# Graph aggregation: one wait per gather, slots freed singly, a longer one-hot ring, and TensorE's step words read one step ahead

**Trace summary.** The page is one execution under the profiler, slowest core; times in us unless marked ns, Lnnn a source line. Parts: engine busy times, 40 slices in busy tenths (PEclk is TensorE's granted clock), DMA queues, the critical chain, the costliest instruction groups (busy, mean ns, idle before and its releaser), DMA issues. The chain is left out here.

```text
span 4081.4 us, 36733 instructions
## 1 busy us (share of the span) xinstructions
PE 2898.8 (71%) x9194; PEld 1446.8 (35%) x9195; DVE 2190.1 (54%) x3514; ACT 572.4 (14%) x968; POOL 1622.5 (40%) x1595
## 2 busy tenths in 40 slices
PE   6777817777776785199997797826778776448990
PEld 2334412222222453155553344412223222335660
DVE  5467685555554576723221414486555555685444
ACT  2000110000000562011111210011000000331110
POOL 0646106666664000044442165305666665002216
PEclk9988959889998886599998898968999999658995
DMA  4225306666664112046554536304666665143337
GB/s 149 65 67 104 112 14 176 173 173 176 183 178 139 50 74 97 0 112 155 137 150 99 133 84 136 102 0 137 179 180 182 177 178 163 57 151 107 124 113 235
DMA packets 330781, 512.31 MB, mean 126 GB/s; under 512 B 172499, under 2 KB 178115, under 8 KB 329999
## 3 DMA queue, kind: packets, MB, share of 16 engines
q0 software_dynamic: 113824, 311.79, 29.2%
q1 hardware_dynamic: 92975, 194.79, 13.7%
q10 hardware_dynamic: 123840, 3.94, 1.7%
HBM read 423.45 MB, written 86.92 MB: 125 GB/s over the span
## 5 line engine op out<-in xcount | busy, mean ns | idle before, releaser
L1012 PE MATMUL bank<-aggregate_zg,aggregate_onehot 128*128 x2112 | 1071.8, 651 | 384.1 <-issue 220.1
L956 POOL DMA_INDIRECT aggregate_zg<-z_rows,src_groups x940 | 890.8, 948 | 861.1 <-POOLq L2207 336.0
L997 DVE TENSOR_TENSOR aggregate_zg<-aggregate_zg,bank 128x1024 f32<-128x1024 f32 x470 | 573.7, 1221 | 616.2 <-DMA aggregate_zg<-z_rows,src_groups 596.3
L1012 PEld LDWEIGHTS bank<-aggregate_zg,aggregate_onehot 128*128 128x128 f32 x2112 | 401.1, 202 | 1053.6 <-issue 1051.4
L378 POOL DMA_INDIRECT front_d<-src_scores,src_chunks x320 | 323.5, 1011 | 264.7 <-DMA src_scores<-s_src 89.8
L1617 POOL DMA_INDIRECT exp_xg<-hn_rows,exp_gather_tok x64 | 72.0, 1125 | 535.9 <-DVE exp_gather_tok L1679 417.2
L676 PE MATMUL bank<-front_w,front_table 128*120 128x512 bf16 x960 | 251.1, 400 | 28.7 <-DVE front_w L553 28.7
L977 DVE TENSOR_TENSOR aggregate_onehot<-bank,columns 128x256 f32<-128x256 f32 x528 | 216.1, 418 | 53.6 <-PE bank L1012 35.6
L939 ACT COPY acc<-bank 128x512 f32<-128x512 f32 x60 | 35.2, 586 | 1394.7 <-PE bank L1012 837.4
L1761 PE MATMUL bank<-exp_w,exp_h_t 128*117 128x512 f32 x512 | 225.7, 595 | 0.7 <-ACT exp_h_t L1708 0.7
L1753 PE MATMUL bank<-exp_xg_t,exp_w 128*128 128x468 f32 x512 | 203.7, 556 | 0.7 <-ACT exp_xg_t L1697 0.7
(11 more groups left out here) (390 smaller groups left out, 3465.0 us busy)
## 6 DMA issues: line engine op xcount, KB each, us to landing
exp_w<-in_L_ffn_w SPq DMA_DIRECT2D x32, 1024.0 KB
slot_out<-exp_y SPq DMA_DIRECT2D x66, 256.0 KB
z_rows<-front_z SPq DMA_DIRECT2D x60, 256.0 KB
hn_rows<-fin_xn SPq DMA_DIRECT2D x20, 768.0 KB, 3.5
aggregate_zg<-z_rows,src_groups POOLq DMA_INDIRECT x940
front_early<-src_key SPq DMA_DIRECT2D x16, 640.0 KB
front_early<-src_tile SPq DMA_DIRECT2D x16, 640.0 KB
front_edge<-src_key SPq DMA_DIRECT2D x16, 640.0 KB
```

The lines of the kernel that those rows point to most:

```text
L956: pool.indirect_dma_start(zg[:, r, j, :], None, k.z_rows[:, :], bass.IndirectOffsetOnAxis(k.src_groups[:, n:n + 1], 0)).then_inc(gathered[ ...
L997: v.tensor_tensor(z, z, bcast_last(scales[:, at:at + J * H], DH), ALU.mult).then_inc(msg_ready, 1)
L1012: mm = nc.tensor.matmul(k.banks[:, bass.ds((x >> 8) & (OPEN - 1), 1), :].rearrange("p a n -> p (a n)"), onehot[:, n % RING, j, :], zg[:, b ...
```

**Timings so far.**

- Time, median of 3 runs: 4086.47 us (4069.29 to 4093.36)
- Profiled execution: its own time: 4083.08 us
- Span of its trace: 4081.4 us
- Granted TensorE clock, mean: 0.86 of full speed
- Busy: TensorE / VectorE / GpSimd / ScalarE: 71% / 54% / 40% / 14% of the span
- First and last gather issue over the two aggregations: 603.6 us, 3480.2 us
- Gathers of the aggregations: busy, idle before them: 890.8 us, 861.1 us (336.0 us of it ahead of the two stages)

**Computes.**

```python
# layer 0: 8 heads x 64
z = jnp.einsum('ni,hoi->nho', h, Wfc)
alpha = ex / denom[dst]
msg = alpha[:, :, None] * z[src]
out = jax.ops.segment_sum(msg, dst, num_segments=N)
# layer 1, the same sum
msg = h_src * alpha[:, :, None]
out = jnp.zeros((n, h_, d_), x.dtype).at[dst].add(msg)
```

**Change tried.** Freed slots are reported for every group instead of every second one, from the first group on. The first gather of a group (from the ninth group on) waits only for its slot; the second gather only for the landing of the third gather before it. The one-hots are made up to 22 steps ahead instead of 23, in a ring of 27 instead of 24. TensorE reads a step's word and splits it into registers between the two products of the step before, and it waits for the bank first, then for the one-hot, then for the group. To make room, a table of source indices is loaded only as far as it is used, and two score tables move into the stage that uses them.

```diff
-LOOK = NT - SLOTS + 1
-RING = LOOK + 1
+LOOK = NT - SLOTS
+RING = LOOK + 5
...
-                    sp.dma_start(k.src_chunks[:, :], I["src_chunks"]).then_inc(lists_loaded, 16)
+                    sp.dma_start(k.src_chunks[:, :], I["src_chunks"][:, G0 * J * CH:]).then_inc(lists_loaded, 16)
...
-                    if g >= SLOTS and g % 2 == 0:
-                        pool.wait_ge(slot_free, (g - SLOTS) // 2 + 1)
+                    if g >= SLOTS:
+                        pool.wait_ge(slot_free, g - SLOTS + 1)
                     for j in range(J):
                         n = g * J + j
-                        if n >= IN_FLIGHT:
+                        if n >= IN_FLIGHT and (j > 0 or g < SLOTS):
                             f, i = divmod(n - IN_FLIGHT, J)
                             pool.wait_ge(gathered[slot(f)][i], (f // SLOTS + 1) * 16)
...
-                for n in range(1, NGR - SLOTS + 1, 2):
+                for n in range(NGR - SLOTS):
                     sp.wait_ge(summed, sp.value_load(k.group_freed[0:1, n:n + 1], min_val=1, max_val=STEPS))
                     sp.sem_inc(slot_free, 1)
...
+                def word(n):
+                    x = pe.value_load(k.step_word[0:1, n:n + 1], min_val=WORD + 1, max_val=NT * WORD + NGR)
+                    group, tile = nc.snap(x & (WORD - 1), [mybir.EngineType.PE], min_val=1, max_val=NGR), nc.snap(x >> 8, [mybir.EngineType.PE], min_val=1, max_val=NT)
+                    return group, tile, nc.snap(x & (SLOTS - 1), [mybir.EngineType.PE]), nc.snap(tile & (OPEN - 1), [mybir.EngineType.PE])
+
+                group, tile, at, bank = word(0)
                 for n in range(STEPS):
-                    x = pe.value_load(k.step_word[0:1, n:n + 1], min_val=WORD + 1, max_val=NT * WORD + NGR)
+                    pe.wait_ge(zeroed, tile)
                     pe.wait_ge(onehot_ready, n + 1)
-                    pe.wait_ge(zeroed, x >> 8)
-                    pe.wait_ge(msg_ready, x & (WORD - 1))
+                    pe.wait_ge(msg_ready, group)
                     for j in range(J):
-                        mm = nc.tensor.matmul(k.banks[:, bass.ds((x >> 8) & (OPEN - 1), 1), :].rearrange("p a n -> p (a n)"), onehot[:, n % RING, j, :],
-                                              zg[:, bass.ds(x & (SLOTS - 1), 1), j, :].rearrange("p a n -> p (a n)"), start=False, stop=True, skip_group_check=True)
+                        mm = nc.tensor.matmul(k.banks[:, bass.ds(bank, 1), :].rearrange("p a n -> p (a n)"), onehot[:, n % RING, j, :],
+                                              zg[:, bass.ds(at, 1), j, :].rearrange("p a n -> p (a n)"), start=False, stop=True, skip_group_check=True)
+                        if j == 0 and n + 1 < STEPS:
+                            coming = word(n + 1)
                     mm.then_inc(summed, 1)
+                    group, tile, at, bank = coming
...
-        k.src_chunks = sb("src_chunks", [P, NG * J], I32)
+        k.src_chunks = sb("src_chunks", [P, GS * J * CH], I32)
...
-        k.s_src = sb("s_src", [P, NT, H], F32)
-        k.s_dst = sb("s_dst", [P, NT, H], F32)
```

More of the change, by code:

```diff
@@ L76 @@
 assert TBLK * 2 + GS == GC and all(len(a) == GC + GS for a in TURNS_AT) and HT * H <= P and HT * 2 == NT
-assert NT % TB == 0 and MT % TB == 0 and NT % CB == 0 and SLOTS % 2 == 0 and NGR < WORD and GP <= P and J == 2 and PQ * Q0 == CAP and NG >= NGR and P * CH * GC * J == EPAD
+assert NT % TB == 0 and MT % TB == 0 and NT % CB == 0 and NGR < WORD and GP <= P and J == 2 and PQ * Q0 == CAP and NG >= NGR and P * CH * GC * J == EPAD
 class Chain:
@@ L231, in front @@
         table = sb("table", [P, 3, NT, H], BF16)
+        s_src, s_dst_nodes = sb("s_src", [P, NT, H], F32), sb("s_dst", [P, NT, H], F32)
         room = d[:, KC * D:]
@@ L332, in _ @@
                 sp.wait_ge(s_copied, 2)
-                sp.dma_start(k.src_scores.rearrange("(t p) h -> p t h", p=P), k.s_src[:, :, :]).then_inc(s_stored, 16)
+                sp.dma_start(k.src_scores.rearrange("(t p) h -> p t h", p=P), s_src[:, :, :]).then_inc(s_stored, 16)
                 keys, tiles = (a.rearrange("(c f) -> c f", c=CH)[:, 0:S] for a in (k.src_key, k.src_tile))
@@ L373, in pick @@
                         for c in range(CH):
-                            n = ((G0 + i) * J + j) * CH + c
+                            n = (i * J + j) * CH + c
                             at = (i * J + j) * P + c * H
@@ L397, in _ @@
                     pool.indirect_dma_start(k.first_scores[:, :], bass.IndirectOffsetOnAxis(k.first_edge[:, n:n + 1], 0),
-                                            k.s_dst[:, n, :], None).then_inc(scattered, 16)
+                                            s_dst_nodes[:, n, :], None).then_inc(scattered, 16)
                 if layer == 1:
@@ L444, in _ @@
                 scores = k.ps[5][:, 0:NT * 2 * H].rearrange("p (t s h) -> p t s h", t=NT, s=2)
-                v.tensor_copy(k.s_src[:, :, :], scores[:, :, 0, :]).then_inc(s_copied, 1)
-                v.tensor_copy(k.s_dst[:, :, :], scores[:, :, 1, :]).then_inc(s_copied, 1)
+                v.tensor_copy(s_src[:, :, :], scores[:, :, 0, :]).then_inc(s_copied, 1)
+                v.tensor_copy(s_dst_nodes[:, :, :], scores[:, :, 1, :]).then_inc(s_copied, 1)
                 dve.wait_ge(s_copied, 2)
-                left = k.s_src[:, :, :]
+                left = s_src[:, :, :]
                 for part in range(3):
```

**Forecast.** The prediction took GpSimd's gather issue to bound both aggregations: 4086 us less 62 us for single waits and 45 us for slots freed singly gave about 3980 us, range 3910 to 4050 us.

**After the run.** New time over old: 1.0116, so slower.

The kernel with the change took 4126.1 us (median; 4095.64 to 4156.26). The kernel before took 4082.23 us beside it on the same chip, so the ratio is 1.0116, with a 95% interval of 1.0078 to 1.0154: the change is slower by 1.2%, about 44 us. The profiled execution took 4140.91 us, its span is 4138.8 us.

What follows compares the result with a forecast made beforehand.

Steps and rivals of the forecast that it cites:

- GpSimd sets the pace, TensorE mostly waits for data.: In both aggregations GpSimd's two gather issues per group set the pace, with 243 us of stall; TensorE mostly waits.
- The gap of 0.82 us against 0.30 is a fixed cost of a second wait; 62 us net.: At a pair's first gather: one wait less removes about 0.53 us each, 124 us in all; half returns.
- Slots freed singly: 45 us.: GpSimd's 98 us of slot waits in the aggregations: single freeing shortens the tail, removes others, and gains 45 us.
- The ring and TensorE's preparation count little.: In the aggregations: longer ring removes seldom-binding VectorE waits; TensorE's preparation matters only when starved; both count little.
- The named way to no gain,: In the aggregations: landings come later by the issue's gain, shorter look-ahead lengthens the tail; 4090 us, same 0.11.

**Why the prediction was wrong.**

The prediction said 3980 us, faster; the kernel is slower by 1.2% (4126.1 us against 4082.23 us).

**The main cause.** The prediction held that GpSimd sets the pace and that TensorE mostly waits for data. In the trace of the kernel before, TensorE stood idle for 372 us between the products of the two aggregations, and for 288 us of this the scaled group and the one-hot that it needed were ready. What held it was its own instruction stream, which reads a word for each step and works on registers, and in which single register instructions last some 0.7 us instead of under 0.2. So the stalls of GpSimd were in large part slack. Taking one of its waits away moved its wait to the slots, which TensorE frees, while TensorE's stalls and its products became longer. Three measurements show it:

- With only the landing wait taken from the first gather of a pair, and all else as before, the kernel was 0.86% slower (ratio 1.0086, 1.0059 to 1.0113), and the two aggregations took 1508 us, as long as with the whole change (1506 us; 1457 us before). This edit, which was to bring most of the gain, is enough for the whole loss.
- With the whole change but TensorE's step table as constants, so that it neither read nor computed a register, it was 1.9% faster than the kernel before (0.9812, 0.9771 to 0.9853).
- With the kernel before and constants in TensorE's and SyncE's programs, and gathers, slots and ring untouched, it was 1.7% faster (0.9826, 0.9759 to 0.9893), and TensorE's idle time with its data ready was 54 us instead of 288.

The rest of the change, slots freed singly, the ring and TensorE's new loop, comes to about nothing in sum: on one chip the change (with a wait added that was always satisfied) took 4144.03 us, and the kernel before with the one wait taken away 4138.09 us. Why TensorE's register instructions stall, and why more of them do when GpSimd issues with fewer waits (254 instead of 217 in that run, with TensorE's program unchanged), stays open.

How the traces show it. TensorE's time over both aggregations, from the records: its products, its idle time while the scaled group or the one-hot was not yet there, its idle time with both there, the idle spells over 3 us, and the time at the lower of its two clock levels:

| | products, us | idle, data not ready, us | idle, data ready, us | spells over 3 us | at the lower clock, us |
|---|---|---|---|---|---|
| before | 1071.8 | 84.2 | 287.5 | 15 | 198 |
| after | 1106.7 | 30.1 | 355.9 | 53 | 396 |
| after, old TensorE loop | 1096.4 | 36.4 | 353.9 | 60 | 399 |
| before, one wait taken away | 1103.3 | 49.6 | 342.1 | 60 | 447 |
| before, constants on both | 1029.6 | 306.3 | 54.3 | 7 | 51 |

Of the 49 us that the change lost here, 35 us are longer products and 14 us are idle time. In the first aggregation after the change 163 us of TensorE's idle time stand between the products of one step, where there is no data to wait for, only the next word, and 25 us between steps. TensorE's timeline before the change (start us, busy us, idle before it and what ended it):
```profile
1035.21 1.98 PE L1012 MATMUL bank<-aggregate_zg,aggregate_onehot 128*128 x4 [1.63 <-DVE aggregate_zg L997]
1038.22 1.98 PE L1012 MATMUL bank<-aggregate_zg,aggregate_onehot 128*128 x4 [1.03 <-DVE aggregate_zg L997]
1041.02 1.98 PE L1012 MATMUL bank<-aggregate_zg,aggregate_onehot 128*128 x4 [0.82 <-DVE aggregate_zg L997]
```
and after it, at a like place:
```profile
1022.01 16.68 PE L1019 MATMUL bank<-aggregate_zg,aggregate_onehot 128*128 x32 [3.96 <-issue]
...
1042.13 3.78 PE L1019 MATMUL bank<-aggregate_zg,aggregate_onehot 128*128 x4 [3.43 <-issue]
1047.17 16.06 PE L1019 MATMUL bank<-aggregate_zg,aggregate_onehot 128*128 x32 [1.26 <-issue]
1065.26 1.12 PE L1019 MATMUL bank<-aggregate_zg,aggregate_onehot 128*128 x2 [2.04 <-issue]
```
The first stretch shows a starved TensorE: each step of 1.98 us waits for its scaled group. The second waits for nothing that the profile shows ("issue"), then runs through eight steps that had piled up. Over both aggregations, the idle time of the engines by what ended it, before:
```profile
  DMA aggregate_zg<-z_rows,src_groups: 715.5, 554
...
  DVE aggregate_onehot L977: 104.6, 53
  SPq L963: 97.9, 31
  DVE aggregate_zg L997: 55.8, 50
```
and after:
```profile
  DMA aggregate_zg<-z_rows,src_groups: 752.9, 574
...
  SPq L964: 259.3, 113
  DVE aggregate_onehot L978: 21.5, 11
  DVE aggregate_zg L998: 13.3, 4
```
TensorE's waits for one-hots and groups, as this view puts them down, fell from 160 to 35 us, but this was no gain: in the first aggregation its data lay ready 11.75 us in the median instead of 2.85, and GpSimd's wait for slots (SPq) rose from 97.9 to 259.3 us. TensorE's idle time that "issue" ended is 362.6 us on the page after and 220.1 us before: that is where the waits for data went.

**"GpSimd sets the pace, TensorE mostly waits for data."** This was the step that failed first. It rested on GpSimd's stall of 243 us and on TensorE's busy time, 525 us of some 700. Busy time does not hold the register instructions: TensorE looked three quarters busy, and most of the last quarter went to its own stream. In the row from which it was read, most of TensorE's idle time (114 of 196 us) was ended by "issue", not by data. That had been the sign; by the times at which data were ready it is 288 of 372 us over both aggregations.

**"The gap of 0.82 us against 0.30 is a fixed cost of a second wait; 62 us net."** As a cost of any second wait it is refuted: with one added to the change that is already satisfied, the gap stays 0.30 us. In the kernel before, the wait was one for a landing that did bind, and as an instruction of its own: the gather started some 0.7 us after it (wait seen ending at 3398.25 us, gather at 3398.95 us in the raw record). From the last packet of the landing to the gather it was 1.07 us (median), against 0.61 us where, after the change, a gather carries the wait itself. So a delay of some 0.5 us was real there. Taken away, the gap did go, 0.6 us at every pair, but it came back as waits for slots: 97.9 to 234.3 us in the kernel before with that one edit. The "62 us net" was a loss of 36 us between the medians.

**"Slots freed singly: 45 us."** The sign was right, inside the change: with slots freed in pairs again the change was slower still (1.0251 instead of 1.0116, in two separate comparisons). It is a gain on what the other parts lose, and what it would bring alone was not tried. The long waits of the tail did become several shorter ones.

**"The ring and TensorE's preparation count little."** What TensorE's preparation cost is not settled. By the ratios to the kernel before it is some 0.9% in the wrong direction (1.0116 with the new loop, 1.0028 with the old one), but these come from two separate comparisons, in which the kernel before took 4082.23 and 4130.12 us, and in the traces the aggregations differ by 6 us only (1506 and 1500 us). That such a loop can cost much is shown: with the word read behind the second product, 12 instructions per step instead of the old loop's 10, the change took 4229.95 us against 4142.18 us with the old loop on the same chip. The reason given was the wrong way about: the preparation matters where TensorE is not starved. The longer ring was not tried alone; with constants on both engines, waits for one-hots were 4.5 us with the short ring and 5.6 us with the long one.

**The named way to no gain,** landings that come later by what the issue gained and a longer tail, 4090 us, was nearer in its number but not in its mechanism: the wait that grew is the one for slots, by 161 us.

**What was there to gain.** With constants in TensorE's and SyncE's programs the kernel before took 4030.97 us and the change 4017.1 us, that is 0.9826 and 0.9795 of the kernel before. The gathers, slots and ring together are worth 14 us (0.3%), with overlapping intervals, even when TensorE reads nothing; the reading of words is worth about 2%. Whether they would bring more is open: with these constants SyncE's reports of freed slots came late, which makes up 93 of the 121 us that GpSimd's waits for slots then cost with the change, and 16 of 49 us without it.

**Most of the loss shows at the clock.** Products are longer after the change, 675 instead of 651 ns in the mean, which makes 35 us of TensorE's busy time. The first aggregation before and after (us, busy time and instructions of PE, PEld, DVE, ACT, POOL, granted clock, DMA share, GB/s):
```profile
603.60:1337.20 733.60, 537.25 (x1064) 200.84 (x1061) 379.90 (x514) 32.30 (x56) 445.38 (x470) 0.92 0.60 169
```
```profile
618.90:1365.30 746.40, 552.26 (x1064) 211.41 (x1061) 379.59 (x514) 32.26 (x56) 443.94 (x470) 0.87 0.59 166
```
The granted clock, which stands at 1.2 or 2.4 GHz, is 0.87 of full speed in this stretch instead of 0.92 (0.86 instead of 0.93 in the second aggregation). Each of the 58 spells at the lower level in the two aggregations after the change began behind an idle spell of TensorE, such as the 3.96 and 3.43 us above. TensorE's idle time hardly grew in sum, from 372 to 386 us, but it came in longer pieces, and the time at the lower level doubled, from 198 to 396 us. With constants on both engines the kernel before was idle for 361 us, in shorter pieces, and spent 51 us at the lower level. So the slower products follow from the stalls of the stream.

**What stays open:** why register instructions become slow, and more of them with fewer waits of GpSimd, see below; what the new loop costs by itself; and why slots in pairs cost as much as 1.3% with as many slow instructions.

**What to carry to other kernels.**

Before an engine's stall is called the pace, look at what the engine that frees its buffers does between its busy records: idle time ended by "issue" on an engine that reads registers in its loop can be its own instructions, and is then no slack. Take one wait away alone and see if the waits' sum falls or only moves. Per-step values that can be known ahead belong in constants: here this brought about 2%. Before the ratios of two separate comparisons are subtracted, see whether the traces show the same difference.

**What the hardware showed unexpectedly.**

Instructions on registers, most of them 0.02 to 0.16 us long, last about 0.7 us in spells, without a wait, and the read of a word up to twice that. Some of TensorE's instructions in such a spell, in the first aggregation after the change, in raw time (10.68 us more than the profile's, so that 920.97 here is 910.29 there):
```
start us, us, instruction, line
915.231 0.703 FUSED_REGOPS 1009
...
917.393 0.709 MOVE 1011
...
920.969 1.404 TENSOR_LOAD 1009
...
923.105 0.697 SEQ_ASSERT 1009
923.814 0.685 ALU_OP 1010
924.504 0.012 FUSED_REGOPS 1010
```
In the profile's timeline the end of this spell is the 4.67 us of idle time of TensorE ahead of 914.18:
```profile
907.49 2.02 PE L1019 MATMUL bank<-aggregate_zg,aggregate_onehot 128*128 x4 [0.55 <-issue]
914.18 12.26 PE L1019 MATMUL bank<-aggregate_zg,aggregate_onehot 128*128 x24 [4.67 <-issue]
```
and GpSimd's timeline there is a row of gathers with hardly a gap, which ends for want of a slot:
```profile
908.24 0.94 POOL L957 DMA_INDIRECT aggregate_zg<-z_rows,src_groups  x1 [0.30 <-issue]
909.49 0.94 POOL L957 DMA_INDIRECT aggregate_zg<-z_rows,src_groups  x1 [0.30 <-issue]
910.78 0.94 POOL L957 DMA_INDIRECT aggregate_zg<-z_rows,src_groups  x1 [0.35 <-DMA aggregate_zg<-z_rows,src_groups]
914.17 0.94 POOL L957 DMA_INDIRECT aggregate_zg<-z_rows,src_groups  x1 [2.45 <-SPq L964]
```
The spell ends, at 913.82 us, as the last gather in flight lands (its last packet at 914.06 us). It goes with the gathers: in the first aggregation after the change, with a gather counted from the end of its issue to its last packet, none of 341 register instructions was slow with none in flight, 5.0% of 786 with one and 14.4% of 966 with two. With rows of half the length, 53% were slow (of 223) where 8 to 11 gathers had been issued without a break, and 78% (of 127) behind 12 or more. Half the bytes per gather did not lessen it. (A break is a gap of 0.35 us or more.) The length of such a row is not the whole cause: by this count no row was longer than six gathers before and after the change, and 217 and 347 instructions were slow. With gaps of up to 0.6 us let through, 44% (of 135) were slow after the change where 8 to 11 gathers had been issued, and 68% (of 47) behind 12 or more, in the first aggregation. SyncE's stream is held as well, and with nothing left in its program but waits and increments its reports still came 2.1 to 2.9 us late (median), up to 16.3 us, where a like program that reports pairs came 0.05 us late (median) in the kernel before with the same constants. This would fit a cost of long unbroken rows of gathers, and so a use of the pause that the change took out, but no run here gave a pause of its own, so it is only argued.

The Trainium skill, page "Runtime: NRT & Kernel Launch", section "Instruction fetch mechanics", says that each engine fetches its instructions in blocks of 16 KiB over a DMA queue of its own, mostly hidden behind the issue. The trace agrees on the blocks: in the first aggregation after the change one queue brought a packet of 16 KB about every 38 us, one for 255 of TensorE's records. Whether fetching has a part in the slow spells is open. They do not start with a packet, but they are not spread evenly behind it: after the change 4.6% of the register instructions were slow among TensorE's first 50 records behind a packet, products not counted, and 13.8% among the 75th to the 125th; with the one wait taken from the kernel before it was 3.8% and 15.9%. In the kernel before (5.6% and 5.9%) and with half rows (8.9% and 7.2%) there was no such rise. The same section gives some 200 ns for a register load, from HBM; the word that TensorE reads lies in SBUF, and took 0.30 us undisturbed and 1.40 us in the spell above.
